# Running each expert's layers one and two steps behind its routing, in one sequence with the combining

**Profile.** One profiled execution on the slowest core, in us unless ns is written; L12 is line 12 of the kernel. 1 busy time (PEld: TensorE's weight loads), 2 busy tenths in 40 slices (PEclk: granted clock), 3 DMA queues, 4 the chain that ended last, 5 costly groups with the idle time before them and its releaser, 6 DMA issues.

```text
span 3086.0 us, 58576 instructions
## 1 busy us (share of the span) xinstructions
PE 2569.6 (83%) x21024; PEld 1445.9 (47%) x21048; DVE 1877.5 (61%) x2799; ACT 1186.9 (38%) x1718; POOL 1339.9 (43%) x873
## 2 busy tenths in 40 slices
PE   6478888888718999998966888888871799999898
PEld 4444555555404555534433355555540355553344
DVE  3558999998693333323535799999968433332353
ACT  1132565565443333322212255656543433332221
POOL 0035888887650000004732488888765100000365
PEclk9589999999858999968987999999986799997799
DMA  4222000000201111113542210000011011111343
GB/s 180 100 69 89 18 12 12 7 2 2 93 17 52 51 51 51 68 55 100 151 126 87 70 32 12 18 7 2 2 63 48 35 52 52 67 51 62 91 128 120
DMA packets 106779, 177.84 MB, mean 58 GB/s; under 512 B 15365, under 2 KB 61446, under 8 KB 104230
## 3 DMA queue, kind: packets, MB, share of 16 engines
q1 hardware_dynamic: 106246, 170.38, 17.0%
q10 hardware_dynamic: 288, 4.19, 0.3%
HBM read 109.39 MB, written 65.01 MB: 57 GB/s over the span
## 4 chain that ended last, share of the span: by engine, by line
PE 49%; POOL 24%; issue 15%; DVE 7%; ACT 2%; DMA 2%; DVEq 1%; POOLq 0%; SPq 0%; ACTq 0%
POOL p_lo L624 19%; PE ps L1603 11%; PE ps L1626 11%; PE ps L1704 4%; PE ps L1707 4%; PE ps L1705 4%; PE ps L1684 2%; PE ps L1683 2%; PE ps L1616 2%; PE ps L1443 1%; PE ps L1583 1%; POOL xf L647 1%; PE ps L1643 1%; PE ps L1381 1%; PE ps L1452 1%
## 5 line engine op out<-in xcount | busy, mean ns | idle before, releaser
L624 POOL TENSOR_TENSOR p_lo<-p 128x1024 f16<-128x1024 f32 (+2 forms) x424 | 776.6, 1854 | 172.6 <-ACT p L776 171.3
L776 ACT ACTIVATE p<-ps 128x1024 f32<-128x1024 f32 (+2 forms) x640 | 569.6, 895 | 334.5 <-PE ps L1516 331.1
L1089 DVE TENSOR_REDUCE row_max<-ps 128x1 f32<-128x512 f32 (+2 forms) x1120 | 609.9, 599 | 75.2 <-PE ps L1455 44.7
L684 POOL TENSOR_TENSOR o_th<-o_th,mu_l 128x512 f32<-128x512 f32 x128 | 195.2, 1551 | 1028.6 <-DMA o_th<-logits_scratch 1028.4
L1452 PE MATMUL ps<-k_stack,q_stack 96*128 96x512 f16 (+3 forms) x1280 | 391.8, 358 | 88.7 <-DVE row_max L1089 67.9
L1516 PE MATMUL ps<-v_stack,p 128*128 128x65 f16 x4352 | 364.7, 197 | 48.5 <-POOL p_lo L624 47.3
L1494 PE MATMUL ps<-q_stack,k_stack 97*128 97x512 f16 (+3 forms) x1280 | 372.8, 362 | 35.9 <-ACT p L776 30.3
L1516 PEld LDWEIGHTS ps<-v_stack,p 128*128 128x128 bf16 x4352 | 315.8, 100 | 106.2 <-POOL p_lo L624 65.2
L1516 PE MATMUL ps<-v_stack,p_lo 128*128 128x65 f16 x4352 | 363.2, 196 | 0.0
L1111 DVE TENSOR_TENSOR p_lo<-p 128x1024 f16<-128x1024 f32 (+1 forms) x216 | 313.7, 1457 | 30.2 <-ACT p L776 30.2
L1626 PE MATMUL ps<-xln_h,o_tl 128*128 128x512 f16 x1024 | 320.2, 379 | 0.1
(11 more groups left out here) (226 smaller groups left out, 4154.6 us busy)
## 6 DMA issues: line engine op xcount, KB each, us to landing
logits_scratch<-l_st SPq DMA_DIRECT2D x64, 512.0 KB, 3.5
o_th<-logits_scratch SPq DMA_DIRECT2D x128, 256.0 KB, 3.2
q_stack<-qk_scratch SPq DMA_DIRECT2D x96, 128.0 KB, 2.9
qk_scratch<-o_tl SPq DMA_DIRECT2D x40, 256.0 KB, 2.2
x_scratch<-xf SPq DMA_DIRECT2D x32, 256.0 KB, 2.0
w_sb<-in_L_ffn_W_dram SPq DMA_DIRECT2D x32, 256.0 KB, 2.9
o_th<-in_L_ffn_W_dram SPq DMA_DIRECT2D x32, 256.0 KB
mu_h<-x_scratch SPq DMA_DIRECT2D x8, 1024.0 KB, 7.9
```

The costliest lines, as they stand in the source:

```text
L624: pool.tensor_tensor(p_lo[:, u % 4, 0:w], p32[:, u % 4, 0:w], p_hi[:, u % 4, 0:w], ALU.subtract).then_inc(lo_pool, 1)
L776: act.activation(p32[:, u % 4, 0:w], scores_of(u, w), ACT.Exp, scale=SM_SCALE).then_inc(exp_done, 1)
L1089: dve.reduce_max(row_max[:, (w // NA + AHEAD) % 2, i, p:p + 1], ps[:, RING_BANK["unit", w], 0:cols], AX.X).then_inc(a_max, 1)
```

**Timings so far.**

| what | value |
|---|---|
| median of three runs | 3085.52 us |
| the profiled execution's own time | 3087.76 us |
| its span | 3086.0 us |
| TensorE busy, of the span | 2569.6 us (83%) |
| mean granted clock of TensorE | 0.894 of full |
| one step of phase 3, from one step's row to the next | 23.79 us, TensorE busy throughout, clock 1.00 |
| 128x512 half-precision matmuls there, start to start | 0.216 us |
| phase 5 of sample 0, first matmul to the end | 1412.06 to about 1604 us |

**Task.**

```python
x_ln, x_n, mu_n = layernorm(x) * gamma + beta, l2norm(x_ln) * scale, l2norm(mu)
logits   = einsum('bnd,des->bnes', x_n, mu_n)            # 2048 tokens x (16 experts x 128 slots)
dispatch = softmax(logits, axis=1)                        # over the tokens
combine  = softmax(logits.reshape(B, N, E * S), axis=-1)  # over all slots
slot_in  = einsum('bnd,bnes->besd', x_ln, dispatch)
h        = gelu(einsum('besd,edh->besh', slot_in, W1) + b1)
slot_out = einsum('besh,ehd->besd', h, W2) + b2
out      = einsum('bsd,bns->bnd', slot_out.reshape(B, E * S, D), combine)
```

**Modification.** Phases 3, 4 and 5 become one phase without barriers between them. The steps are no longer a hardware loop but written out for all 16 experts. In step t TensorE also applies W2 and b2 to expert t - 2 (`slots_out`), and W1 to expert t - 1 as before. ScalarE takes one expert's GELU at each step's end, followed by a one-column exponential; the scaling of the slots stays at the step's end, and copying the turned slots out (`slots_transposed`) moves behind the second copy of the logits (`copy_out(n + 1, 1)`). b2 is split at the start into a high and a low half-precision part and added by one half-precision matmul against a selecting matrix. The maxima over the experts are worked out inside the last step. The last two experts' layers are placed among the first units of the combining. The mu parts are fetched per expert into a ring of three instead of all at once, W2 into a ring of two, and several buffers get memory of their own or other neighbours.

```diff
-                def slots_transposed(e, r):
+                def slots_transposed(e):
                     act.wait_ge(st_ps, b * E + e + 1)
-                    act.activation(slot_t[:, r], ps[:, 7, :].rearrange("p (k q) -> p k q", k=KT), ACT.Copy).then_inc(st_sb, 1)
-
-                def step(t, r, before, after):
-                    n = b * NT + t
-                    if before:
-                        slots_transposed(t - 1, 1 - r)
-                    high_part(n, r, 0)
-                    high_part(n, r, 1)
-                    if after:
-                        copy_out(n + 1, 0)
-                        copy_out(n + 1, 1)
-                    high_part(n, r, 2)
-                    if after:
-                        numerators(n + 1, 1 - r)
-                    high_part(n, r, 3)
-
-                    act.wait_ge(prod_ps, n + 1)
-                    act.wait_ge(r_done, n + 1)
-                    act.activation(slot_in[:, r, :], ps[:, 6, :], ACT.Copy, scale=rden[:, r:r + 1]).then_inc(prod_done, 1)
+                    act.activation(slot_t[:, e % 2], ps[:, 7, :].rearrange("p (k q) -> p k q", k=KT), ACT.Copy).then_inc(st_sb, 1)
+
+                def slots_scaled(e):
+
+                    act.wait_ge(prod_ps, b * E + e + 1)
+                    act.wait_ge(r_done, b * E + e + 1)
+                    act.activation(slot_in[:, e % 2, :], ps[:, 6, :], ACT.Copy, scale=rden[:, e % 2:e % 2 + 1]).then_inc(prod_done, 1)
+
+                def gelu(e):
+
+                    act.wait_ge(hp_done, b * E + e + 3)
+                    act.activation(h_pre[:, e % 2, :], h_pre[:, e % 2, :], ACT.Gelu).then_inc(gelu_done, 1)
+                    act.activation(warm[:, 1:2], warm[:, 0:1], ACT.Exp)
+
+                def high_slots(e):
+                    act.wait_ge(so_ps, b * E + e + 1)
+                    act.activation(so_h[:, e, :], ps[:, 7, :], ACT.Copy).then_inc(so_hi, 1)
+
...
                 copy_out(b * NT, 0)
                 copy_out(b * NT, 1)
                 numerators(b * NT, 0)
-                mixture_steps(act, step)
-                slots_transposed(E - 1, 1)
+                for t in range(E):
+                    n, r = b * NT + t, t % 2
+                    if t + 1 < E:
+                        copy_out(n + 1, 0)
+                    if t >= 2:
+                        high_slots(t - 2)
+                    high_part(n, r, 0)
+                    high_part(n, r, 1)
+                    if t + 1 < E:
+                        copy_out(n + 1, 1)
+                    if t:
+                        slots_transposed(t - 1)
+                    if t + 1 == E:
+
+                        act.wait_ge(mb_ps, b + 1)
+                        act.activation(token_max[:, :], ps[:, 0:4, :].rearrange("p a n -> p (a n)"), ACT.Copy).then_inc(mb_done, 1)
+                    high_part(n, r, 2)
+                    if t + 1 < E:
+                        numerators(n + 1, 1 - r)
+                    high_part(n, r, 3)
+                    if t + 1 < E:
+                        slots_scaled(t)
+                        if t:
+                            gelu(t - 1)
+                gelu(E - 2)
+                exponential(0)
+                slots_scaled(E - 1)
+                exponential(1)
+                high_slots(E - 2)
+                exponential(2)
+                slots_transposed(E - 1)
+                exponential(3)
+                exponential(4)
+                gelu(E - 1)
+                exponential(5)
+                exponential(6)
+                high_slots(E - 1)
+                for u in range(7, NG * E):
+                    exponential(u)
                 end_phase(act, b, 3)
-                for q in range(4):
-                    act.activation(h_pre[:, 4 * q:4 * q + 4, :], h_pre[:, 4 * q:4 * q + 4, :], ACT.Gelu).then_inc(gelu_done, 1)
-                for e in range(E):
-                    act.wait_ge(so_ps, b * E + e + 1)
-                    act.activation(so_h[:, e, :], ps[:, e % 2, :], ACT.Copy).then_inc(so_hi, 1)
-
-                act.wait_ge(mb_ps, b + 1)
-                act.activation(token_max, ps[:, 4:8, :].rearrange("p a n -> p (a n)"), ACT.Copy).then_inc(mb_done, 1)
-                end_phase(act, b, 4)
-                for u in range(NG * E):
-                    act.wait_ge(d_done, b * (NG * E) + u + 1)
-                    act.activation(l_in[:, u % RING, :], l_in[:, u % RING, :], ACT.Exp).then_inc(c_exp, 1)
-                end_phase(act, b, 5)
...
+                def low_slots(e):
+                    dve.wait_ge(so_hi, b * E + e + 1)
+                    dve.tensor_tensor(so_l[:, e, :], ps[:, 7, :], so_h[:, e, :], ALU.subtract).then_inc(so_lo, 1)
+
...
+                for t in range(E):
+                    n, r = b * NT + t, t % 2
+                    if t + 1 < E:
+                        half_maximum(n + 1, 1 - r, 0)
+                    else:
+
+                        dve.wait_ge(mt_ps, b + 1)
+                        dve.reduce_max(m_col[:, :], ps[:, 0:4, :].rearrange("p a (t n) -> p (a t) n", n=P), AX.X).then_inc(mt_max, 1)
+                        dve.wait_ge(mt_max, b + 1)
+                        for q in range(2):
+                            dve.wait_ge(st_l[q], (b + 1) * (E * 16) + 16)
+                        settle(dve)
+                        dve.tensor_copy(max_rep, m_col[:, :].unsqueeze(2).to_broadcast([P, NT, P])).then_inc(mt_rep, 1)
+                    if t >= 2:
+                        low_slots(t - 2)
                     low_part(n, r, 0)
                     low_part(n, r, 1)
-                    if after:
-                        maxima(n + 1, 1 - r)
-                    if before:
+                    if t + 1 < E:
+                        half_maximum(n + 1, 1 - r, 1)
+                        slot_maximum(n + 1, 1 - r)
+                    if t:
                         hidden(t - 1)
                     low_part(n, r, 2)
                     low_part(n, r, 3)
                     sums_inverse_of(n, r)
-                    if after:
+                    if t + 1 < E:
                         running_maxima(n + 1, False)
 
...
+                def low_numerators(u):
+                    dve.wait_ge(c_exp, b * (NG * E) + u + 1)
+                    dve.tensor_tensor(c_lo[:, u % RING, :], l_in[:, u % RING, :], c_hi[:, u % RING, :], ALU.subtract).then_inc(c_low, 1)
 
...
+                low_numerators(0)
+                low_numerators(1)
+                low_slots(E - 2)
+                low_numerators(2)
+                hidden(E - 1)
+                low_numerators(3)
+                low_numerators(4)
+                low_numerators(5)
+                low_numerators(6)
+                low_slots(E - 1)
+                for u in range(7, NG * E):
+                    if u > E and u % E == 2:
+                        outputs(u // E - 1)
+                    low_numerators(u)
...
-                def slots_turn(e, r):
-
-                    pe.wait_ge(prod_done, b * NT + e + 2)
-                    pe.wait_ge(hp_done, b * E + e + 2)
+                def slots_turn(e):
+
+                    pe.wait_ge(prod_done, late * E + e + 1)
+                    if e:
+                        pe.wait_ge(so_lo, late * E + e)
                     for k in range(KT):
-                        mm = pe.transpose(ps[:, 7, k * P:(k + 1) * P], slot_in[:, r, k * P:(k + 1) * P], identf[:, :])
+                        mm = pe.transpose(ps[:, 7, k * P:(k + 1) * P], slot_in[:, e % 2, k * P:(k + 1) * P], identf[:, :])
                     mm.then_inc(st_ps, 1)
 
-                def hidden(e, r, i1):
-                    pe.wait_ge(st_sb, b * E + e + 1)
-                    pe.wait_ge(ld_w1[r], (b * (E // 2) + i1) * 16)
+                def hidden(e):
+                    pe.wait_ge(st_sb, late * E + e + 1)
+                    pe.wait_ge(ld_w1[e % 2], (late * (E // 2) + e // 2 + 1) * 16)
                     for k in range(KT):
-                        mm = pe.matmul(ps[:, 7, 0:S], w1_sb[:, r, k, :], slot_t[:, r, k, :], start=(k == 0), stop=(k == KT - 1))
+                        mm = pe.matmul(ps[:, 7, 0:S], w1_sb[:, e % 2, k, :], slot_t[:, e % 2, k, :], start=(k == 0), stop=(k == KT - 1))
                     mm.then_inc(hp_ps, 1)
 
-                def step(t, r, before, after, loads=1):
-                    n = b * NT + t
-                    if after:
+                def slots_out(e):
+                    pe.wait_ge(gelu_done, late * E + e + 1)
+                    pe.wait_ge(ld_w2[e % 2], (late * (E // 2) + e // 2 + 1) * 16)
+                    pe.matmul(ps[:, 7, :], h_pre[:, e % 2, :], w2_sb[:, e % 2, :], start=True, stop=False)
+                    pe.matmul(ps[:, 7, :], pick_b2[:, e:e + 1].to_broadcast([32 + E, P]), b2_hl[:, :], start=False, stop=True).then_inc(so_ps, 1)
+
+                def combine(u):
+                    c, e = divmod(u, E)
+                    r = u % RING
+                    pe.wait_ge(c_low, last * (NG * E) + u + 1)
```

(226 more changed lines are left out.)

68 lines of the change are left out of this document (24 added, 44 removed).

**Estimate beforehand.** TensorE's tail, about 81 us a sample, was taken to lie wholly on the path; replacing it by 57 to 58 us, plus 3 us gained in the combining, saves 26 us a sample, 52 for two: 3033 us, between 3005 and 3060.

**After the run.** The edit saved 1.5% of the run time.

The changed kernel took 3040.64 us (median, 3038.89 to 3041.71) against 3085.35 us of the kernel before measured beside it: ratio 0.9854, 95% interval 0.9837 to 0.9871, 44.7 us less. The spans of the two profiled executions, 3086.0 and 3038.8 us, differ by 47.2 us.

A forecast was written before the change was run, and what follows sets the result against it.

The forecast's parts named there:

- Moving W2 and b2 into the steps at 1.3 us each, with no loss of clock: In the steps, TensorE: W2 1.05 us at full clock plus selecting matmul about 0.2, over 13 steps, 16 us a sample.
- The feared fall of the clock in the steps: Rival: new wait and 32-bit work halve the clock in four steps per sample, about 3220 us; slower by over 0.2%: 0.04.
- A new wait of 1.85 us in each of 14 steps: Before W1 in each step, TensorE waits for the turned slots' copy: about 1.85 us, 14 steps, 26 us a sample.
- the case without the wait: In the steps: if the wait for the slots' copy is hidden after all, the time is near 2985 us.
- The last step 8 us longer: Last step of each sample: maxima, W2 and about 2 us of waiting for VectorE add 8 us together.
- 7 us for the last two experts' layers: Among the combining of each sample: the last two experts' layers cost another 7 us.
- 3 us gained by the combining at a higher clock: Combining of each sample: starting at a higher clock gains 3 us.
- The half clock taken as what the 32-bit work of such a tail costs: Tail, last mixing to first combining: W2 and b2 double from 1.05 us each at clock 0.50; about 81 us on the path.

**Why the prediction was right, and where it went wrong.**

**The cause of the outcome.** The kernel became 44.7 us faster (47.2 us by the spans) because a tail of 81.6 us a sample, from the last mixing to the first combining, shrank to 4.5 us, while 53 us a sample came back in the steps, the last step and the combining. Over a third of that tail was not work but the clock: from the third expert on TensorE's granted clock was 0.50 (1.2 GHz) instead of 1.00 (2.4 GHz). The 16 experts took 60.0 us where 16 x 2.11 us at full clock make 33.8, and spreading the maxima took 6.7 us instead of about 3.7, together 29 us. The one-partition 32-bit matmul of b2 is what brought the clock down. With that matmul alone replaced by the half-precision selecting one, in the kernel before, the clock stayed at 1.00 under these matmuls, the tail was 43 us and the kernel took 3009.14 us, 80 us less than the 3089.49 us of the kernel before beside it. By the spans that is 75 us less than the kernel before and 28 us less than the whole change. With it fed from 128 partitions instead of one, still 32-bit, the clock also stayed at 1.00 and the kernel took 3019.87 us against 3087.96 us. What the rest of the change did on top was to trade the remaining 43 us of tail for 4.5 us of hand-over and the 53 us elsewhere, 26 of them a wait of 1.86 us in each of 14 steps: with ScalarE's copy of the turned slots put back ahead of the second copy of the logits, the changed kernel took 2988.06 us.

**Moving W2 and b2 into the steps at 1.3 us each, with no loss of clock.** Right: 1.27 us by the rows, the clock 1.00 in every step read. The two parts were each off by 0.1 us and cancelled, which was luck: W2 took 0.95 us where 1.05 was put down, the selecting matmul 0.32 where about 0.2 was. The feared fall of the clock in the steps did not come, not even with b2 as a one-partition 32-bit matmul there (3062.81 us, a step 0.7 us longer, clock 1.00).

**A new wait of 1.85 us in each of 14 steps, because the turned slots stand behind the second copy.** Right: 28 waits, and with the two copies exchanged the span was 52.1 us shorter, 1.86 us for each wait. The forecast for the case without the wait, near 2985 us, is borne out by the 2988.06 us. Together the steps grew by 44.0 us a sample where 13 x 1.3 + 14 x 1.85 = 42.8 make the forecast (13 x 1.3 is 16.9 us, which the prediction wrote as 16).

**The last step 8 us longer.** Right: 22.65 against 14.8 us.

**7 us for the last two experts' layers, less 3 us gained by the combining at a higher clock.** The 3 us are the mis-sized term. The hand-over took 4.5 us and the combining, with 2.3 us of W1, W2 and b2 in it, grew by 1.5 us: it gained 0.8 us, not 3 (2.3 is 0.97 for W1 and 1.35 for W2 and b2, start to start). The old start, with a clock of 0.80 in its first 12 us, had lost only 2.4 us to the clock, and the clock also fell in the new hand-over (0.88, then 0.91 in the first 12 us of the combining). So the two cost 6 us, not 4. With 1.2 us more in the steps and a tail of 81.6 us instead of 81, this makes the saving 24 us a sample instead of 26, 4 to 5 us in all; the rest of the distance from 3033 to 3040.6 us is the difference of about 2.5 us between the fall of the spans and that of the medians, and rounding. Placing these layers among the combining's first units was worth 7.6 us a sample: with all of them ahead of it the span was 15.2 us longer.

**The half clock taken as what the 32-bit work of such a tail costs, with nothing dense beside it.** Wrong, though the sum did not suffer, as the tail went whole either way. All of the 81 us seemed to need the move. With W2 alone in that tail (b2 left out: 3005.91 us) there was nothing dense either, TensorE was busy 12.64 of 16 us, and the clock stayed at 1.00. The selecting matmul was booked only as a price of 0.2 us in a step; put into the old tail it held the clock through all 16 experts and the spreading of the maxima.

The page "TensorE: Matmul & The Clock Gate" of the Trainium skill, section "Why this matters for your kernels", ties a drop of the clock in mid-kernel to idle gaps between bursts of matmuls. By that rule the old tail, where TensorE was busy 16.00 of 16 us, would have kept its clock and been 81.6 - 29 = 52.6 us long, against the 4.5 + 53 us that the change puts in its place: a loss of about 5 us a sample. The trace disagrees, with 0.50 in that stretch, and the measurement decides. Where there was a gap, it agrees: with the selecting matmul alone in the old kernel the clock was 0.51 in the stretch in and right behind the wait of 8.7 us ahead of the combining.

**What to carry to other kernels.**

Where a stretch of matmuls runs at the low clock although TensorE is never idle in it, look for matmuls that use only one partition and change those first, before moving anything: here one matmul's form was worth 75 us by the spans, and the rearrangement on top of it lost 28 us. Only with its new wait removed did it gain, 24 us. When work is moved into a TensorE-bound loop, follow each new operand through the program order of the engine that delivers it; a copy that stands behind another copy which needs TensorE's latest result stops TensorE for both. Time such parts one at a time, since the sum of a change can hide a loss of 52 us.

**What the runs showed of the hardware.**

- The granted clock fell to 0.50 in the third expert of the old tail and stayed there under alternating W2 (128 partitions) and b2 (one partition), with TensorE never idle. Each row here is one matmul of two instructions:

```profile
1338.13 1.12 PE L1684 MATMUL ps<-o_tl,onesf 1*128 1x512 f32 x2
...
1341.29 1.78 PE L1683 MATMUL ps<-o_th,h_pre 128*128 128x512 f32 x2
1343.00 2.07 PE L1684 MATMUL ps<-o_tl,onesf 1*128 1x512 f32 x2
```

  With b2's matmul over 128 partitions, or left out, it kept 1.00 there. Between dense half-precision matmuls, in the steps, the same one-partition matmul did not lower it. How many partitions would have been enough was not tried; 48, in half precision, were.
- At full clock the pair of 32-bit matmuls took 2.11 us from W2 to W2 with b2 of one partition, and 1.74 us (27.9 / 16) with 128: the fuller pair was also the quicker one. The same page and section of the Trainium skill says that a single matmul over 32 partitions takes the same time as one over 128. No run here has 32 in 32 bits; with one partition b2's took 1.05 us from its start to W2's, with 128 0.86 us.
- Loading the GELU's table and then the exponential's again, 1.28 us each, cost nothing in 26 of 28 steps, since ScalarE had nothing to do before the first copy of the logits. In the last step of each sample there are no such logits, and W2 waited 0.65 us for the GELU.
